# Keys and values of an attention block projected through 128 latent numbers instead of by one joined weight, on one Trainium2 core

## The chip, the core and the metric

The kernel runs on one core of one Trainium2 chip. Its engines are TensorE (PE in the profile, with its weight loads shown apart as PEld), VectorE (DVE), ScalarE (ACT), GpSimd (POOL) and SyncE (SP, here only for transfers). The metric is the time of one execution on the device, in microseconds (us); the time given is the median of several executions.

## The reference, cut to what matters

Sixteen images are cut into 36 patches of 16 x 16 x 3 numbers and projected to 256 numbers each; with a class token, an embedding of positions and a layer norm they make 37 tokens per image. 77 text tokens are put behind them, so each of the 16 samples has 114 tokens of 256 numbers. An attention block and a feed-forward block with ternary weights follow. The attention, cut:

```
h   = concat([tok(x), txt], axis=1)            # 16 x 114 x 256
z   = layernorm(h)
k_eff = (W_dq.T @ W_uq.T @ W_uk)               # 256 x 128, per head 16 x 128
v_eff = (W_uv.T @ W_o.T)                       # 128 x 256
c_kv  = z @ W_dkv.T                            # 114 x 128 per sample: shared by keys and values
q     = z @ W_dq.T @ W_uq.T                    # 16 heads of 16
att   = softmax(causal((q @ k_eff) @ c_kv.T / sqrt(16)))
y     = (att @ c_kv) @ v_eff
h     = h + y
h     = h + ffn(layernorm(h))                  # gate, up (256 -> 1024), silu, product, down
```

All that bears on the change is that the keys of all heads are c_kv times a 128 x 256 matrix and the values are c_kv times another one, where c_kv is z (256 numbers per token) times W_dkv.T.

## The kernel before, in words

The 16 samples are worked in 8 pairs (`PAIRS`), with x = 0 and 1 inside a pair. Each engine has one list of instructions, written out by hand, and the lists meet only through semaphores. An `iteration(i)` on each engine holds the attention of pair i and, woven into it, the feed-forward of pair i-1 and the rest of that of pair i-2. Iterations 0, 1 and 7 are written out, 2 to 6 are a loop with the same body. An iteration has two halves, one for each sample of the pair. I call the half with x = 0 the first half and that with x = 1 the second.

**Set-up.** PE first multiplies the small weight matrices (L1136 to L1158). `w_qkv` (128 partitions x 2 blocks of 128 x 768) gets the joined query weight W_dq.T W_uq.T (times 1/4) in its first 256 columns; `kv_eff` (128 x 512) gets the key and the value matrix on the latent side (L1151 to L1156); and two matmuls of 512 columns with `dkv_sb` (W_dkv) make from it the joined weights of keys and values on the 256 input numbers (L1157, L1158), which ACT copies to the last 512 columns of `w_qkv` (L508, L510). After that PE waits for the normalized tokens of pair 0, transposes them (`transpose_xn`, L966), and projects queries (`project_q(0)`) and keys (`project(S_ps[:, 0], 1, s_k_ps)`, L1162).

**Each pair.** `transpose_xn(i)` turns the normalized tokens of both samples (2 x 114 columns) into bank M0; ACT copies them to `xnT` (L514). `project_q` and `project_k` (both L977) each make 2 output halves of 128 partitions x 228 columns, each summed over 2 blocks of the 256 inputs: 4 matmuls of 228 columns each, into bank M1. `project_v` (L994) makes the values token by token, 2 samples x 2 input blocks: 4 matmuls of 256 columns, into M0. All of these are in 32-bit floats, and the profile shows two records for each such matmul. ACT copies queries to `qT` (L520), keys twice to `kT` with a mask for even and odd heads (L525), values to `vone` (L530).

**Order on PE in iteration i** (the instructions between which the change falls), first half: the last `transpose_y` of the pair before (L1080), `scores` (L1022, L1012, L1029), `transpose_hid(i-2, 1)` (L1126), `project_v(i)`, `gate(i-1, 0, 0)` (L1105), `down(i-2, 1)` (L1133), `scores_T(i, 0)` (L1038, which waits for DVE's row maxima L704), `transpose_max` (L1048, bank M0), `up` (L1119), `gate`, `add_max` (L1054), `up`, `values` (L1068, bank M0). Second half: `scores(i, 1)`, `transpose_y`, `transpose_xn(i+1)` (L970), `transpose_hid(i-1, 0)`, `project_q(i+1)`, `transpose_fx(i-1, 1)` (L1093), `down(i-1, 0)`, `gate(i-1, 1, 0)`, `transpose_max(i, 1)`, `scores_T(i, 1)`, `up`, `add_max`, `gate(i-1, 1, 1)`, `up`, `project_k(i+1)`, `values(i, 1)`, `transpose_fx(i, 0)`, `transpose_y(i, 1)`.

**Order on ACT**, second half: copy of `xnT` (L514), of the turned hidden numbers `hT` (L563), of `fxT` (L549), tanh (`th`, L555), copy of the maxima `maxT` (L535), copy of `qT`, tanh, the two exponentials of 912 columns (`prob`, L540), the two copies of `kT`, copy of `yT` (L545), `fxT`, and the scaling `hq` (L559). In the first half the copies of `hT` (L563) and of the values (`vone`, L530) come first. In iteration 0 the rounding of the feed-forward weights (L572) is in ACT's list too, and two token embeddings (L960) are in PE's.

**DVE and POOL** are not touched. The row maxima of the first half (L704, two of 912 columns) come behind the attention output of the sample before, its residual on POOL (L404) and layer-norm statistics (L720, L726).

The two lines that say how keys are projected before:

```
mm = pe.matmul(bank[:, f * 2 * T:(f + 1) * 2 * T], w_qkv[:, k, s * E + f * P:s * E + (f + 1) * P],
               xnT[:, k], start=k == 0, stop=k == EK - 1)          # for f in 2 halves, k in 2 blocks
```

Of the kernel before, what the change touches and what calls it, by code (L numbers as in the profile page):

```python
# [29 lines left out]
P = 128  # L30
# [7 lines left out]
T = IMG + TXT  # L38
# [33 lines left out]
def fusion_kernel(nc, patches, txt, tok_w, tok_rows, w_query, w_attn, w_gateT, w_upT, w_downT, identity,  # L72
                  consts, out):
    with ExitStack() as ctx:
# [32 lines left out]
        w_qkv = sb("w_qkv", [P, EK, 3 * E])  # L107
# [32 lines left out]
        xnT = sb("xnT", [P, EK, 2 * T])  # L140
        halves = sb("halves", [P, 2])
# [74 lines left out]
        wkv_ps = sem("wkv_ps")  # L216
        wkv_sb = sem("wkv_sb")
# [22 lines left out]
        s_xnT = sem("s_xnT")  # L240
        s_q_ps = sem("s_q_ps")
# [240 lines left out]
        def _(act):  # L482
# [18 lines left out]
            act.activation(w_qkv[:, :, 0:E], G_ps[:].rearrange("p (k e) -> p k e", k=EK), ACT.Copy,  # L501
                           scale=HS ** -0.5).then_inc(wq_sb, 1)
            act.wait_ge(const_ps, 1)
            act.copy(const_h[:], S_ps[:, 1, 0:WIDE + 2 * ROW + 2 * T]).then_inc(set_const, 1)
            act.wait_ge(keff_ps, 1)
            act.copy(kv_eff[:], G_ps[:]).then_inc(keff_sb, 1)
            act.wait_ge(wkv_ps, 1)
            act.copy(w_qkv[:, 0, E:3 * E], U_ps[:]).then_inc(wkv_sb, 1)  # L508
            act.wait_ge(wkv_ps, 2)
            act.copy(w_qkv[:, 1, E:3 * E], G_ps[:]).then_inc(wkv_sb, 1)  # L510

            def evac_xnT(i):
                act.wait_ge(s_xnT_ps, i + 1)
                act.copy(xnT[:].rearrange("p k t -> p (k t)"), M0[:, 0:EK * 2 * T]).then_inc(s_xnT, 1)  # L514

# [58 lines left out]
            def iteration(i, last=False):  # L574
                first, second = i is 0, i is 1
                if not (first or second):
                    evac_hT(i - 2, 1)
                if not first:
                    evac_v(i)
                    tanh(i - 1, 0, 0)  # L580
                evac_max(i, 0)
                if not first:
                    tanh(i - 1, 0, 1)
                exp(i, 0)
                if first:
                    evac_v(i)
                evac_yT(i, 0)
                if first:
                    round_weights(0, wg_f)
                if not first:  # L590
                    quant(i - 1, 0)

                if not last:
                    evac_xnT(i + 1)
                if not first:
                    evac_hT(i - 1, 0)
                    evac_fxT(i - 1, 1)
                    tanh(i - 1, 1, 0)
                if first:
                    evac_q(i + 1)  # L600
                    round_weights(1, wu_f)
                evac_max(i, 1)
                if not (first or last):
                    evac_q(i + 1)
                if not first:
                    tanh(i - 1, 1, 1)
                exp(i, 1)
                if not last:
                    evac_k(i + 1)
                evac_yT(i, 1)  # L610
                evac_fxT(i, 0)
                if first:
                    round_weights(2, wd_f)
                if not first:
                    quant(i - 1, 1)

            evac_xnT(0)
            evac_q(0)
# [323 lines left out]
        def _(pe):  # L942
# [31 lines left out]
            def project(bank, s, done):  # L974
                for f in range(HALVES):
                    for k in range(EK):
                        mm = pe.matmul(bank[:, f * 2 * T:(f + 1) * 2 * T], w_qkv[:, k, s * E + f * P:s * E + (f + 1) * P],  # L977
                                       xnT[:, k], start=k == 0, stop=k == EK - 1)
                mm.then_inc(done, 1)

            def project_q(i):
                pe.wait_ge(s_xnT, i + 1)
                if i is not 0:
                    pe.wait_ge(s_y, i * 2 - 1)
                project(M1, 0, s_q_ps)

            def project_k(i):
                pe.wait_ge(s_q, i + 1)
                project(M1, 1, s_k_ps)

            def project_v(i):
                for x in range(2):
                    for k in range(EK):
                        mm = pe.matmul(M0[0:T, x * E:(x + 1) * E], xnT[:, k, x * T:(x + 1) * T],  # L994
                                       w_qkv[:, k, 2 * E:3 * E], start=k == 0, stop=k == EK - 1)
                mm.then_inc(s_v_ps, 1)
# [46 lines left out]
            def transpose_max(i, x):  # L1043
                pe.wait_ge(s_nmp, (i * 2 + x) * 2 + 2)
                if x == 0 and i is not 0:
                    pe.wait_ge(s_v, i + 1)
                for c in range(HPB):
# [100 lines left out]
            embed(0)  # L1148
            pe.wait_ge(wq_sb, 2)
            pe.wait_ge(ld_attn, N_ATTN)  # L1150
# [4 lines left out]
            mm.then_inc(keff_ps, 1)  # L1155
            pe.wait_ge(keff_sb, 1)  # L1156
            for k, ps in enumerate((U_ps, G_ps)):  # L1157
                pe.matmul(ps[:], dkv_sb[:, k * P:(k + 1) * P], kv_eff[:], start=True, stop=True).then_inc(wkv_ps, 1)  # L1158
            transpose_xn(0)
            project_q(0)  # L1160
            pe.wait_ge(wkv_sb, 2)
            project(S_ps[:, 0], 1, s_k_ps)  # L1162

            def iteration(i, last=False):
# [47 lines left out]
                if not last:  # L1212
                    project_q(i + 1)
# [4 lines left out]
                transpose_max(i, 1)  # L1218
# [103 lines left out]
```

## Time and profile before

| what | value |
|---|---|
| median of 3 runs | 279.3 us (278.95, 279.3, 281.14) |
| profiled execution, its own time | 277.63 us |
| span in the profile | 275.8 us |
| around the span | 1.83 us |
| busiest engine in the page | PE, 223.2 us, 81% of the span |

The profile shows one execution. Its times are from the start of the span. PE's busy time is made of pipelined matmuls whose ends are modelled. A row of the timeline merges neighbouring instructions of one line; in brackets stands how long the engine was idle before, and what released it.
### The profile page before, as it was taken

To read this page: it belongs to the slowest core of one execution; us is meant where nothing else is said; L and a number is where in the kernel's file an instruction comes from. 1 tells how busy PE (TensorE), PEld (TensorE's weight loads), DVE (VectorE), ACT (ScalarE), POOL (GpSimd) and SP (SyncE) were. 2 spreads that over 40 slices of the span, in tenths; PEclk is the share of its full clock that TensorE was granted. 3 is DMA by queue.
4 is the path that set the end of the run, shared out by engine and by line. 5 is a ranking of instruction groups with operands and counts; after the bars stand their busy time and mean duration, and the time that the engine had idled before them with its cause. 6 is when DMAs were issued, how large, how long until landed. Compare 5 with 4: busy or idle time off the path is not lost.

```text
span 275.8 us, 7240 instructions
## 1 busy us (share of the span) xinstructions
PE 223.2 (81%) x2795; PEld 165.8 (60%) x2795; DVE 187.3 (68%) x411; ACT 137.9 (50%) x198; POOL 70.8 (26%) x211
## 2 busy tenths in 40 slices
PE   3396784598966999899989989998999899877625
PEld 3164562485744868486767657684776777554415
DVE  0132389614877587877896787878769977777871
ACT  2113743441352275657565664846575566556541
POOL 3011025402441322232323142232323221231300
PEclk9999998769999799999999999999999999999977
DMA  7996610000000010000000000000000000000001
GB/s 222 331 380 203 193 35 0 1 2 12 18 7 17 8 29 2 21 19 0 17 0 17 0 17 0 17 0 17 17 0 17 0 17 2 19 17 4 17 0 35
DMA packets 8835, 11.92 MB, mean 43 GB/s; under 512 B 1396, under 2 KB 6804, under 8 KB 8818
## 3 DMA queue, kind: packets, MB, share of 16 engines
q1 hardware_dynamic: 8225, 11.42, 13.0%
q10 hardware_dynamic: 593, 0.26, 0.4%
q8 instruction: 11, 0.18, 0.3%
q14 instruction: 6, 0.05, 0.1%
HBM read 9.36 MB, written 1.87 MB: 41 GB/s over the span
## 4 chain that ended last, share of the span: by engine, by line
PE 53%; DVE 20%; ACT 15%; issue 5%; DMA 3%; POOL 2%; ACTq 1%; DVEq 0%; POOLq 0%
PE M L977 7%; PE S_ps L1038 5%; PE GU_ps L1126 5%; PE GU_ps L1105 5%; PE GU_ps L1133 5%; ACT prob L540 4%; PE M L994 4%; DVE hs L767 4%; ACT th L555 4%; PE GU_ps L960 3%; DMA ident_h<-consts 3%; DVE hid L761 3%; ACT kT L525 3%; PE GU_ps L1119 3%; PE M L960 3%
## 5 line engine op out<-in xcount | busy, mean ns | idle before, releaser
L704 DVE TENSOR_REDUCE nmax<-S_ps 114x8 f32<-114x912 f32 x32 | 33.9, 1100 | 7.5 <-PE S_ps L1029 7.5
L977 PE MATMUL M<-xnT,w_qkv 128*128 128x228 f32 x120 | 30.6, 405 | 3.0 <-ACT xnT L514 3.0
L555 ACT ACTIVATE th<-GU_ps,xs 114x512 f32<-114x512 f32 x29 | 19.9, 687 | 21.1 <-PE GU_ps L1105 21.1
L977 PEld LDWEIGHTS M<-xnT,w_qkv 128*128 128x128 f32 x120 | 25.2, 217 | 6.1 <-ACT xnT L514 3.4
L540 ACT ACTIVATE prob<-S_ps 114x912 f32<-114x912 f32 x32 | 27.9, 928 | 1.2 <-PE S_ps L1054 1.2
L404 POOL TENSOR_TENSOR h<-h,y 114x256 f32 (+1 forms) x16 | 11.6, 727 | 60.7 <-DVE y L712 60.7
L755 DVE SCALAR_TENSOR_TENSOR ga<-th,GU_ps 114x512 f32<-114x512 f32 x29 | 19.9, 685 | 5.0 <-ACT th L555 4.9
L559 ACT ACTIVATE hq<-hid,hs 114x1024 f32<-114x1024 f32 x16 | 18.4, 1150 | 9.6 <-DVE hs L777 8.9
L1068 PE MATMUL M<-prob,vone 114*32 114x114 f32 x512 | 17.5, 266 | 6.9 <-ACT prob L540 6.3
L761 DVE TENSOR_TENSOR hid<-ga,GU_ps 114x512 f32<-114x512 f32 x29 | 19.9, 688 | 4.3 <-PE GU_ps L1119 2.6
L563 ACT ACTIVATE hT<-GU_ps 128x912 bf16<-128x912 f32 x15 | 14.0, 930 | 14.3 <-PE GU_ps L1126 14.3
L1068 PEld LDWEIGHTS M<-prob,vone 114*32 114x32 f32 x512 | 11.4, 109 | 14.8 <-ACT prob L540 11.2
L767 DVE TENSOR_REDUCE hs<-hid 114x1 f32<-114x1024 f32 x16 | 19.5, 1219 | 0.5
L1126 PE MATMUL GU_ps<-ident,hq 114*128 114x114 f32 x120 | 16.0, 281 | 3.4 <-ACT hq L559 3.4
L1119 PE MATMUL GU_ps<-wu,fxT 128*114 128x512 bf16 x58 | 18.2, 396 | 0.1
L1105 PE MATMUL GU_ps<-wg,fxT 128*114 128x512 bf16 x58 | 17.6, 384 | 0.0
L1038 PE MATMUL S_ps<-qT,kT 32*114 32x114 f32 x512 | 17.1, 269 | 0.0
L1126 PEld LDWEIGHTS GU_ps<-ident,hq 114*128 114x128 f32 x120 | 13.2, 150 | 5.8 <-ACT hq L559 3.9
L1133 PE MATMUL GU_ps<-wd,hT 128*114 128x256 bf16 x120 | 15.8, 275 | 1.0 <-ACT hT L563 1.0
L545 ACT COPY yT<-M 128x456 f32<-128x456 f32 x16 | 8.8, 549 | 15.3 <-PE M L1068 15.3
L1029 PE MATMUL S_ps<-kT,qT 32*114 32x228 f32 x256 | 16.1, 367 | 0.0
L398 POOL TENSOR_TENSOR nmax_p<-nmax,ones 114x16 bf16<-114x16 f32 x16 | 5.6, 349 | 40.3 <-DVE nmax L704 40.3
(156 smaller groups left out, 446.4 us busy)
## 6 DMA issues: line engine op xcount, KB each, us to landing
pat<-patches SPq DMA_DIRECT2D x8, 303.0 KB, 8.6
out<-res SPq DMA_DIRECT2D x16, 112.0 KB
h<-txt SPq DMA_DIRECT2D x1, 1078.0 KB
wg_f<-w_gateT SPq DMA_DIRECT2D x1, 1024.0 KB, 11.0
wu_f<-w_upT SPq DMA_DIRECT2D x1, 1024.0 KB, 13.0
wd_f<-w_downT SPq DMA_DIRECT2D x1, 1024.0 KB, 15.4
w_emb<-tok_w SPq DMA_DIRECT2D x1, 768.0 KB, 7.2
attn<-w_attn SPq DMA_DIRECT2D x1, 640.0 KB, 9.1
```

Source lines behind the costliest of these rows:

```text
L540: act.activation(prob[0:T, 2 * n:2 * n + 2].rearrange("p g c t -> p g (c t)"), S_ps[0:T, 2 * n:2 * n + 2, 0:4 * T], ACT.Exp).then_inc(s_pr ...
L555: act.activation(th[0:T, x, n], banks[n][0][0:T], ACT.Tanh, scale=xs[0:T, x, 2:3]).then_inc(s_th, 1)
L704: dve.tensor_reduce(nmax[0:T, p * 2 * HPB:(p + 1) * 2 * HPB].rearrange("p (j c) -> p j c", j=2), S_ps[0:T, p * 2:p * 2 + 2, 0:HPB * T].rea ...
L761: dve.tensor_tensor(hid[0:T, x, n * HALF:(n + 1) * HALF], ga[0:T, x, n], banks[n][1][0:T], ALU.mult).then_inc(s_hid, 1)
L767: dve.tensor_reduce(hs[0:T, x, 0:1], hid[0:T, x], AX_X, ALU.max, apply_absolute_value=True).then_inc(s_hs, 1)
L977: mm = pe.matmul(bank[:, f * 2 * T:(f + 1) * 2 * T], w_qkv[:, k, s * E + f * P:s * E + (f + 1) * P], xnT[:, k], start=k == 0, stop=k == EK ...
L1038: mm = pe.matmul(S_ps[0:T, j, c * T:(c + 1) * T], kT[row(j), c % 2, c // 2, x * T:(x + 1) * T], qT[row(j), c // 2, x * T:(x + 1) * T], sta ...
L1068: mm = pe.matmul(YT_ps[at:at + COL, hd // HPB], vone[0:T, x, hd], prob[0:T, hd % 8 // 2, hd // 8 * 2 + hd % 2], start=True, stop=True)
L1105: mm = pe.matmul(banks[n][0][0:T], fxT[:, x, k], wg[:, k, n * HALF:(n + 1) * HALF], start=k == 0, stop=k == EK - 1)
L1119: mm = pe.matmul(banks[n][1][0:T], fxT[:, x, k], wu[:, k, n * HALF:(n + 1) * HALF], start=k == 0, stop=k == EK - 1)
L1126: mm = pe.transpose(turned(banks)[:, k // (IK // 2), k % (IK // 2)], hq[0:T, x, k * P:(k + 1) * P], ident[0:T, 0:T])
L1133: mm = pe.matmul(bank[0:T, 0:E], hT[:, x, k], wd[:, k], start=k == 0, stop=k == IK - 1)
```

## The change

The weight `w_qkv` is replaced by `w_q` (queries alone) and `dkvT`, the turned W_dkv. The set-up no longer joins W_dkv with `kv_eff`: PE turns `dkv_sb` in two transposes into U_ps ahead of the `kv_eff` matmuls, and ACT copies 256 columns to `dkvT`; two matmuls of 512 columns and two copies of 512 columns are gone. For each pair a new step `project_lat` makes the 128 latent numbers of 228 tokens with 2 matmuls of 228 columns into M0, ahead of `project_q`, and ACT copies them to `latT` (`evac_lat`, 128 x 228) between the copy of `hT` and that of `fxT`. `project_k` then has 2 matmuls of 228 columns instead of 4, `project_v` 2 of 256 columns instead of 4, both with `latT` and `kv_eff`. New waits: `project_k` for `latT`, `transpose_max(i, 1)` for `latT` of the next pair, since it writes the same bank M0. The wait of `project_q` for `xnT` moves to `project_lat`.

```diff
@@ set-up on ACT
             act.wait_ge(const_ps, 1)
             act.copy(const_h[:], S_ps[:, 1, 0:WIDE + 2 * ROW + 2 * T]).then_inc(set_const, 1)
+            act.wait_ge(dkvT_ps, 1)
+            act.copy(dkvT[:].rearrange("p k e -> p (k e)"), U_ps[:, 0:EK * LAT]).then_inc(dkvT_sb, 1)
             act.wait_ge(keff_ps, 1)
             act.copy(kv_eff[:], G_ps[:]).then_inc(keff_sb, 1)
-            act.wait_ge(wkv_ps, 1)
-            act.copy(w_qkv[:, 0, E:3 * E], U_ps[:]).then_inc(wkv_sb, 1)
-            act.wait_ge(wkv_ps, 2)
-            act.copy(w_qkv[:, 1, E:3 * E], G_ps[:]).then_inc(wkv_sb, 1)
...
+            def evac_lat(i):
+                act.wait_ge(s_lat_ps, i + 1)
+                act.copy(latT[:], M0[:, 0:2 * T]).then_inc(s_lat, 1)
@@ ACT, second half of an iteration
                 if not first:
                     evac_hT(i - 1, 0)
+                if not last:
+                    evac_lat(i + 1)
+                if not first:
                     evac_fxT(i - 1, 1)
                     tanh(i - 1, 1, 0)
...
             evac_xnT(0)
+            evac_lat(0)
             evac_q(0)
@@ PE
-            def project(bank, s, done):
+            def project_lat(i):
+                pe.wait_ge(s_xnT, i + 1)
+                for k in range(EK):
+                    mm = pe.matmul(M0[:, 0:2 * T], dkvT[:, k], xnT[:, k], start=k == 0, stop=k == EK - 1)
+                mm.then_inc(s_lat_ps, 1)
+
+            def project_q(i):
+                if i is not 0:
+                    pe.wait_ge(s_y, i * 2 - 1)
                 for f in range(HALVES):
                     for k in range(EK):
...
+                        mm = pe.matmul(M1[:, f * 2 * T:(f + 1) * 2 * T], w_q[:, k, f * P:(f + 1) * P], xnT[:, k],
+                                       start=k == 0, stop=k == EK - 1)
+                mm.then_inc(s_q_ps, 1)
+
+            def project_k(i, bank=M1):
+                pe.wait_ge(s_lat, i + 1)
+                if bank is M1:
+                    pe.wait_ge(s_q, i + 1)
+                for f in range(HALVES):
+                    mm = pe.matmul(bank[:, f * 2 * T:(f + 1) * 2 * T], kv_eff[:, f * P:(f + 1) * P], latT[:],
+                                   start=True, stop=True)
+                mm.then_inc(s_k_ps, 1)
...
             def project_v(i):
                 for x in range(2):
-                    for k in range(EK):
-                        mm = pe.matmul(M0[0:T, x * E:(x + 1) * E], xnT[:, k, x * T:(x + 1) * T],
-                                       w_qkv[:, k, 2 * E:3 * E], start=k == 0, stop=k == EK - 1)
+                    mm = pe.matmul(M0[0:T, x * E:(x + 1) * E], latT[:, x * T:(x + 1) * T], kv_eff[:, E:2 * E],
+                                   start=True, stop=True)
                 mm.then_inc(s_v_ps, 1)
...
             def transpose_max(i, x, last=False):
...
+                if x == 1 and not last:
+                    pe.wait_ge(s_lat, i + 2)
@@ set-up on PE
             embed(0)
+            pe.wait_ge(ld_attn, N_ATTN)
+            pe.wait_ge(wq_sb, 1)
+            for k in range(EK):
+                mm = pe.transpose(U_ps[:, k * LAT:(k + 1) * LAT], dkv_sb[:, k * P:(k + 1) * P], ident[:])
+            mm.then_inc(dkvT_ps, 1)
             pe.wait_ge(wq_sb, 2)
...
             mm.then_inc(keff_ps, 1)
+            transpose_xn(0)
+            pe.wait_ge(dkvT_sb, 1)
+            project_lat(0)
+            project_q(0)
             pe.wait_ge(keff_sb, 1)
-            for k, ps in enumerate((U_ps, G_ps)):
-                pe.matmul(ps[:], dkv_sb[:, k * P:(k + 1) * P], kv_eff[:], start=True, stop=True).then_inc(wkv_ps, 1)
-            transpose_xn(0)
-            project_q(0)
-            pe.wait_ge(wkv_sb, 2)
-            project(S_ps[:, 0], 1, s_k_ps)
+            project_k(0, S_ps[:, 0])
@@ PE, second half of an iteration
                 if not last:
+                    project_lat(i + 1)
                     project_q(i + 1)
```

## Rows read from the trace of the kernel before

**Rows 1.** The page, part 1: busy us of each engine.

```profile
PE 223.2 (81%) x2795; PEld 165.8 (60%) x2795; DVE 187.3 (68%) x411; ACT 137.9 (50%) x198; POOL 70.8 (26%) x211
```

**Rows 2.** Chain of waits from 150 to 180 us: start us, us, engine, tile, line.

```profile
153.75 0.65 PE M L1080 x4
...
156.65 1.73 PE M L994 x8
...
168.78 1.73 PE M L977 x8
...
174.92 0.69 ACT th L555
175.61 1.64 ACT prob L540 x2
177.25 1.06 ACT kT L525 x2
...
178.87 0.65 PE M L1080 x4
```

**Rows 3.** Timeline, 156 to 160 us, first half of a loop iteration.

```profile
156.49 1.89 PE L994 MATMUL M<-w_qkv,xnT 128*114 128x256 f32 x8
156.69 0.93 ACT L563 ACTIVATE hT<-GU_ps 128x912 bf16<-128x912 f32 x1 [1.55 <-PE GU_ps L1126]
...
157.10 2.12 DVE L704 TENSOR_REDUCE nmax<-S_ps 114x8 f32<-114x912 f32 x2
...
158.22 0.59 PE L1105 MATMUL GU_ps<-wg,fxT 128*114 128x512 bf16 x2
...
158.65 1.04 PE L1133 MATMUL GU_ps<-wd,hT 128*114 128x256 bf16 x8
...
159.62 1.07 PE L1038 MATMUL S_ps<-qT,kT 32*114 32x114 f32 x32
```

**Rows 4.** Timeline, second half of the same iteration.

```profile
168.81 0.93 ACT L563 ACTIVATE hT<-GU_ps 128x912 bf16<-128x912 f32 x1 [0.24 <-PE GU_ps L1126]
...
170.74 0.36 ACT L549 ACTIVATE fxT<-GU_ps 128x228 bf16<-128x228 f32 x1 [1.00 <-PE GU_ps L1093]
...
175.24 1.70 PE L977 MATMUL M<-xnT,w_qkv 128*128 128x228 f32 x8
```

**Rows 5.** Timeline, first half of the last iteration.

```profile
232.03 0.93 ACT L563 ACTIVATE hT<-GU_ps 128x912 bf16<-128x912 f32 x1 [1.55 <-PE GU_ps L1126]
232.04 2.12 DVE L704 TENSOR_REDUCE nmax<-S_ps 114x8 f32<-114x912 f32 x2
...
233.56 0.59 PE L1105 MATMUL GU_ps<-wg,fxT 128*114 128x512 bf16 x2
...
234.96 1.07 PE L1038 MATMUL S_ps<-qT,kT 32*114 32x114 f32 x32
```

**Rows 6.** Timeline of the set-up.

```profile
18.64 1.03 PE L1154 MATMUL GU_ps<-attn 128*128 128x256 f32 x4
...
20.34 1.98 PE L1158 MATMUL GU_ps<-kv_eff,attn 128*128 128x512 f32 x4 [0.68 <-ACT kv_eff L506]
...
23.82 0.61 PE L970 MATMUL M<-ident,xn 114*128 114x114 f32 x4 [1.50 <-DVE xn L695]
...
28.51 1.17 ACT L525 ACTIVATE kT<-S_ps,halves 128x456 f32<-128x456 f32 x2 [1.07 <-PE S_ps L977]
```

**Rows 7.** Windows: stretch, its length, busy us of each engine, then PEclk.

```profile
80.00:82.00 2.00, 0.09 (x1) 0.12 (x2) 1.93 (x5) 0.81 (x1) 0.60 (x2) 1.00 0.00 0
...
88.00:90.00 2.00, 0.00 (x0) 0.00 (x0) 1.90 (x5) 0.00 (x0) 0.24 (x2) 1.00 0.01 1
...
92.00:94.00 2.00, 2.00 (x9) 1.83 (x8) 2.00 (x4) 0.93 (x1) 0.84 (x3) 0.50 0.00 0
```

**Rows 8.** Timeline, second half of iteration 0.

```profile
47.24 3.30 PE L977 MATMUL M<-xnT,w_qkv 128*128 128x228 f32 x8 [2.35 <-ACT xnT L514]
...
55.35 3.41 PE L977 MATMUL M<-xnT,w_qkv 128*128 128x228 f32 x8
```

More of the change, by code:

```diff
@@ L106, in fusion_kernel @@
         kv_eff = sb("kv_eff", [P, 2 * E])
-        w_qkv = sb("w_qkv", [P, EK, 3 * E])
+        w_q = sb("w_q", [P, EK, E])
+        dkvT = sb("dkvT", [P, EK, LAT])
         wg_f = sb("wg_f", [P, EK * INNER])
@@ L140, in fusion_kernel @@
         xnT = sb("xnT", [P, EK, 2 * T])
+        latT = sb("latT", [P, 2 * T])
         halves = sb("halves", [P, 2])
@@ L215, in fusion_kernel @@
         keff_sb = sem("keff_sb")
-        wkv_ps = sem("wkv_ps")
-        wkv_sb = sem("wkv_sb")
+        dkvT_ps = sem("dkvT_ps")
+        dkvT_sb = sem("dkvT_sb")
         wabs = sem("wabs")
@@ L240, in fusion_kernel @@
         s_xnT = sem("s_xnT")
+        s_lat_ps = sem("s_lat_ps")
+        s_lat = sem("s_lat")
         s_q_ps = sem("s_q_ps")
@@ L500, in _ @@
             act.wait_ge(wq_ps, 2)
-            act.activation(w_qkv[:, :, 0:E], G_ps[:].rearrange("p (k e) -> p k e", k=EK), ACT.Copy,
+            act.activation(w_q[:], G_ps[:].rearrange("p (k e) -> p k e", k=EK), ACT.Copy,
                            scale=HS ** -0.5).then_inc(wq_sb, 1)
@@ L972, in transpose_xn @@
                 mm.then_inc(s_xnT_ps, 1)
-            def project(bank, s, done):
+            def project_lat(i):
[6 more added lines that the diff above has]
+                    pe.wait_ge(s_y, i * 2 - 1)
                 for f in range(HALVES):
                     for k in range(EK):
[L977 to L989, printed above, removed]
+                        mm = pe.matmul(M1[:, f * 2 * T:(f + 1) * 2 * T], w_q[:, k, f * P:(f + 1) * P], xnT[:, k],
[9 more added lines that the diff above has]
+                mm.then_inc(s_k_ps, 1)
             def project_v(i):
                 for x in range(2):
-                    for k in range(EK):
-                        mm = pe.matmul(M0[0:T, x * E:(x + 1) * E], xnT[:, k, x * T:(x + 1) * T],
-                                       w_qkv[:, k, 2 * E:3 * E], start=k == 0, stop=k == EK - 1)
+                    mm = pe.matmul(M0[0:T, x * E:(x + 1) * E], latT[:, x * T:(x + 1) * T], kv_eff[:, E:2 * E],
+                                   start=True, stop=True)
                 mm.then_inc(s_v_ps, 1)
@@ L1041, in scores_T, with transpose_max @@
                 mask_chunks(1)
-            def transpose_max(i, x):
+            def transpose_max(i, x, last=False):
                 pe.wait_ge(s_nmp, (i * 2 + x) * 2 + 2)
@@ L1148, in _ @@
             embed(0)
+            pe.wait_ge(ld_attn, N_ATTN)
[3 more added lines that the diff above has]
+            mm.then_inc(dkvT_ps, 1)
             pe.wait_ge(wq_sb, 2)
-            pe.wait_ge(ld_attn, N_ATTN)
             for k in range(EK):
@@ L1217, in iteration @@
                     gate(i - 1, 1, 0)
-                transpose_max(i, 1)
+                transpose_max(i, 1, last)
                 scores_T(i, 1)
```

## The prediction

> **What bounds the kernel now.** I read the busy shares first. PE is busy for 223.2 of 275.8 us and nothing else comes near [rows 1], so a change that lets PE do less looks good on this view. But a share is an average, and PE waits for ACT and DVE at some places in every pair. So the second view is the chain of waits, for one pair of the loop [rows 2]. From one `transpose_y` of the second sample (153.75) to the next (178.87) it takes 25.12 us, and the chain has stretches of two kinds. PE carries it through the projections: the values at 156.65 (1.73 us for eight records, which are 4 matmuls) and the queries at 168.78 (1.73 us for eight). From 174.92 on ACT carries it: tanh, two exponentials, the two key copies, the copy of yT, and PE starts again at 178.87. The projection of the keys, 175.24 to 176.94 [rows 4], is not in the chain: it lies under the exponentials, and the key copy that reads it starts only at 177.25, when ACT is through with them. The third view is the timeline of both halves, for what is late next.
>
> **The price of one step.** In the chain eight records of a projection cost 1.73 us, so four cost 0.86 [rows 2]. That includes the drain of a run's last matmul; records put behind others in the same stream cost a little less. I take 0.80 us for the added `project_lat` (bounds 0.75 and 0.86), and 0.86 for the half that `project_v` loses, because its columns are 256 against 228. The whole PE ledger per pair is +0.80 (latent), -0.80 (keys), -0.86 (values). What matters is where each lies.
>
> **Keys, second half: worth nothing.** They would end about 0.8 us sooner, but ACT copies them after both exponentials. The exponentials begin after a tanh, which waits for the gate matmul ahead of `project_k`. What hides the saving is ACT's 1.64 us of exponentials from 175.61 [rows 2]; `values` wait for the same exponentials. Without that cover it would be worth 0.8 us.
>
> **Latent step, second half: costs its full 0.80 us.** It goes in at 168.78, into a stretch in which PE carries the chain without a gap to 174.92 [rows 2]; all PE work behind it (queries, `transpose_fx`, down, gate, maxima, scores, up, gate) comes 0.80 us later, and with it tanh and all of ACT's chain. ACT's added copy is 128 x 228; the nearest row, the copy of fxT at the same size, takes 0.36 us (170.74, idle 1.00 before it). The copy of hT ends at 169.74 and the latent matmuls at about 169.6 [rows 4]. So the latent copy runs from 169.74 to about 170.15, and the fxT copy behind it, whose input comes 0.80 later now, waits for it not at all. ACT's idle time hides the copy; uncovered it would cost 0.36 to 0.55 (bounds: nothing, and half of the 1.17 us that two 456-column copies take in [rows 6]). The new waits of `project_k` (from 176.0 on) and of the transposed maxima (after 172) find `latT` done two or more us before. Queued behind those waits would be scores, up and gate. The second half: +0.80, bounds +0.75 and +0.86.
>
> **Values, first half: worth 0.30 of 0.86 us.** With 4 records fewer, `gate` could start at 158.22 - 0.86 = 157.36, but it writes the bank that ACT empties with the hT copy, to 156.69 + 0.93 = 157.62 [rows 3]. So gate starts at about 157.7, down 0.43 later (the distance 158.22 to 158.65), and 0.97 later (158.65 to 159.62) the second scores could start: 159.1. They wait for the row maxima, which end at 157.10 + 2.12 = 159.22 and hang on DVE and POOL, not on the values. So they start at 159.3 instead of 159.62: 0.30 gained, bounds 0.20 and 0.40. From there to the transposes of the next pair's tokens PE, ACT and DVE hand on without a reserve, so it stays. In the last iteration DVE has one statistic fewer: the maxima end at 234.16, and the hT copy at 232.96 is what ends the wait. Gate starts at 233.05 instead of 233.56 and the scores at 234.45 instead of 234.96 [rows 5]: 0.50 gained.
>
> **How many of each.** The full pattern stands in iterations 2 to 6. Values gain there 5 x 0.30 and in the last one 0.50: -2.0 us. In iterations 0 and 1 other work covers them (token embeddings, weight rounding): 0. The latent step costs 0.80 in iterations 1 to 6: +4.8 us. In iteration 1 it stands in a stretch at the low clock (0.50 in the window from 92 to 94 us [rows 7]); since the clock came back there by itself, the added records mostly run after that and I keep 0.80 for it (upper bound 1.65, half of the 3.30 us below). In iteration 0 queries and keys both run at the low clock: eight records take 3.30 and 3.41 us [rows 8]. There keys are on the chain, as the embeddings follow on PE. The latent step adds 0.8 to 1.65 and the keys give back 0.8 to 1.7: I take -0.4, bounds -0.9 and +0.9.
>
> **Set-up: the work removed was hidden, the hole costs.** The joined weights (20.34 to 22.32, 1.98 us) lie in a wait for the normalized tokens, which come at 23.82 by DVE and POOL [rows 6]. Taking them out makes nothing earlier. The two transposes of W_dkv add about 0.45 us before 19.67, also hidden in that wait. The projections behind the tokens are 4 + 8 + 4 records instead of 8 + 8. So at equal clock the set-up changes by 0 (bounds -0.2 and +0.4). But PE is now idle from about 20.1 to 23.8, 3.7 us in one piece, where it had 1.5 us. The row from 88 to 90 us shows PE without work, and 92 to 94 shows the clock at 0.50 behind it; behind an almost idle 80 to 82 the clock stayed at 1.00 [rows 7]. The hole in [rows 8] (2.35 us, another a little before) had the low clock behind it too. 3.7 us is longer than any of these, so I expect the clock to drop to 1.2 GHz around the time the tokens come. Transposes (0.4 to 0.6 us) and 16 records (twice 1.73) then cost up to twice their time: up to +3.7 if all of it is at the low clock; if it comes back after some 2.6 us of that work, +1.3. I take +2.0. All that follows hangs on the first keys (28.51 [rows 6]), so this delay reaches the end.
>
> The Trainium skill, "TensorE: Matmul & The Clock Gate", Part 1 (The HAM clock gate), calls the throttled level the default, which only activity of PE lifts, and so speaks against emptying a stretch of PE's that was hidden anyway. By that rule the set-up loses time by work taken away, by the rows of the other holes here likewise. Counting work alone, the sum would be 2.0 us less; that is the second rival below.
>
> **The sum.** +4.8 - 2.0 - 0.4 + 2.0 = +4.4 us. Against the profiled execution's own 277.63 us (275.8 span and 1.83 around it) that is 282.0 us. That execution was 1.7 us faster than the median of the runs shown, 279.3; on that median the same sum gives 283.7 us, which is what I predict: 1.6% slower. I keep to its own range of 281.8 to 286.5: both bounds of the latent step (-0.3, +0.4, and 0.85 more at the low clock), of the values (+-0.5), of iteration 0 and of the set-up (1.3 to 3.7).
>
> **Rivals.**
> *PE's total decides.* If PE at 81% were the limit everywhere, each pair would lose 0.86 us of work: 7 x 0.86 = 6 us, and with 0.5 for waits that appear, 273.8 us. It speaks for this that PE is busy with few gaps in the loop. Against it: the chain leaves PE for ACT from 174.92 to 178.87 in each pair, and the keys' half lies in that part. The place that decides is the stretch from 168.78: this case needs some 0.8 us of waiting on PE between there and 174.92 that the latent step could fill, and the chain shows none [rows 2]. With a reserve of over 0.5 there the sign of the sum turns. 0.09.
> *No drop of the clock in the set-up.* All as forecast but for the +2.0: 281.7 us. For it: the clock stayed up through one hole of over 2 us [rows 7]. Against it: this hole is longer. 0.19.
> *ACT as a new bound.* If the latent copy came late, behind the hT copy and ahead of fxT, and pushed fxT, gate and tanh by another 0.5 us in each of 7 pairs: +3.5 on the sum, 287.2 us. Against it: 1.00 us of idle time before fxT and 0.24 before hT [rows 4]. 0.10.
>
> **How the numbers follow.** The forecast has 0.62. The range of 280.6 to 287.0 holds the forecast and most of the two cases beside it, and leaves out PE's total and the far ends. About 1% (2.8 us) is what a measurement of this kernel can tell from no change. Slower by more, over 282.1: nearly all of the forecast (0.58), the ACT case (0.10) and a third of the case without a drop (0.05), 0.73. Within 1%: 0.18. Faster: 0.09.
>
> **What would show it in the profile after.** The loop's period goes from 25.12 to about 25.6 us. The queries start 0.8 us later after the turned tokens; the gap of PE before `values` in the second half grows, and the keys end nearly 1.7 us before ACT copies them. In the first half PE waits for the row maxima before the second scores. In the set-up PE is idle from 20.1 to 23.8, PEclk shows 0.50 in some window between 23 and 30 us, and the first key copies start at 30 to 31 instead of 28.51. I am wrong if the period stays at or under 25.1 (the latent step was covered), if it is over 26 (a wait came in), or if PEclk is 1.00 all through the set-up with the first key copies at 28.5.

## The result, and the profile after

The changed kernel took 281.35 us in the median of 20 executions (279.38 to 285.96), the kernel before 278.92 us (277.72 to 281.36, 20 executions). The ratio is 1.0067, 95% interval 1.004 to 1.0094: slower by 0.7%, or 1.9 us. It leaves out executions more than 1.5% above the fastest of the same kernel, five of the changed one (284.5 to 286.0 us, mean granted clock 0.922 against 0.937 to 0.957 in its others), which is why the medians stand further apart, by 2.4 us. The forecast was +4.4 us on 279.3. The direction was right, the size was more than twice the measured one. The profiled execution of the changed kernel took 280.93 us (span 279.1), 3.30 us more than that of before (277.63).

First the shares. They answer to [rows 1]: PE is busy 3.5 us less than before, though the span is 3.3 us longer, so all of PE's saved work went into waiting.

The page of the kernel after, part 1 and the clock row of part 2; then the clock row of before:

```profile
PE 219.7 (79%) x2761; PEld 160.7 (58%) x2761; DVE 186.8 (67%) x411; ACT 139.5 (50%) x205; POOL 70.7 (25%) x211
...
PEclk9996898699999799999999999999999999999777
```

```profile
PEclk9999998769999799999999999999999999999977
```

The fourth and fifth digits of the clock row (21 to 35 us) show a low clock that the set-up did not have before; the ninth digit, 6 before, is 9. I cut both executions at the same instructions: the first copy of the keys, then `transpose_y` of the first sample in iteration 1, then that of the second sample at the end of iterations 1, 6 and 7, then the end.

| stretch | before, us | after, us | difference | forecast |
|---|---|---|---|---|
| start to first key copies | 28.51 | 31.34 | +2.83 | +2.0 |
| to transpose_y, first sample of iteration 1 | 61.67 | 59.34 | -2.33 | -0.4 |
| to the end of iteration 1 | 13.34 | 14.11 | +0.77 | +0.8 |
| five iterations of the loop | 125.58 | 127.35 | +1.77 | +2.5 |
| last iteration | 24.09 | 23.65 | -0.44 | -0.5 |
| tail | 22.61 | 23.31 | +0.70 | 0 |

The sum is +3.30. In the table the second line stands out. I take the stretches in order.

**Set-up.** Timeline of the kernel after (answers to [rows 6]):

```profile
19.06 1.03 PE L1176 MATMUL GU_ps<-attn 128*128 128x256 f32 x4
...
24.02 1.02 PE L980 MATMUL M<-ident,xn 114*128 114x114 f32 x4 [3.93 <-DVE xn L705]
...
27.41 3.06 PE L995 MATMUL M<-xnT,w_q 128*128 128x228 f32 x8
...
31.34 1.17 ACT L531 ACTIVATE kT<-S_ps,halves 128x456 f32<-128x456 f32 x2 [0.30 <-PE S_ps L1004]
```

PE waited 3.93 us for the tokens (the set-up's last weight matmuls end at 20.09), where it waited 1.50 before. Eight records of the queries now took 3.06 us; before, 1.73 us was their price at full clock [rows 2]. The windows show the granted clock (last but two columns):

```profile
20.00:22.00 2.00, 0.09 (x1) 0.00 (x0) 1.78 (x6) 0.59 (x1) 0.00 (x0) 1.00 1.02 375
22.00:24.00 2.00, 0.00 (x0) 0.00 (x0) 0.87 (x3) 0.00 (x0) 0.90 (x2) 0.83 0.30 113
...
26.00:28.00 2.00, 2.00 (x6) 1.78 (x7) 0.00 (x0) 0.34 (x1) 0.00 (x0) 0.50 0.75 261
...
30.00:32.00 2.00, 1.24 (x6) 0.83 (x5) 0.00 (x0) 1.20 (x3) 0.00 (x0) 0.96 0.37 80
```

PE did next to nothing in the windows from 20 to 24 us (0.09 and 0.00 us), and in the second of them the clock fell (mean 0.83). The transposes, the latent step and nearly all of the queries ran at 1.2 GHz. From the tokens' transposes to the first key copy it is 7.32 us, against 28.51 - 23.82 = 4.69 before [rows 6]: 2.63 of the 2.83 us. The other 0.20 us is that the tokens came later in this execution.

**Iteration 0.** Timeline (answers to [rows 8]):

```profile
50.07 1.89 PE L987 MATMUL M<-xnT,dkvT 128*128 128x228 f32 x4 [1.99 <-ACT xnT L516]
...
58.83 0.41 PE L1072 MATMUL S_ps<-maxT,const_h 32*114 32x456 bf16 x4 [2.84 <-ACT maxT L541]
59.17 1.04 PE L1004 MATMUL M<-latT,kv_eff 128*128 128x228 f32 x4
60.04 2.75 PE L970 MATMUL GU_ps<-w_emb,pat 128*111 128x256 f32 x12
```

The latent step and the queries ran at the low clock, as the queries did before. But at 59.17 the keys took 1.04 us at full clock; before they took 3.41 us at the low one, and the embedding behind them 3.74 where it takes 2.75 now. The windows between show why it is strange:

```profile
54.00:56.00 2.00, 1.99 (x55) 1.65 (x53) 0.73 (x3) 0.09 (x1) 0.84 (x5) 0.99 0.01 4
56.00:58.00 2.00, 0.00 (x0) 0.00 (x0) 0.00 (x0) 2.00 (x2) 0.00 (x0) 1.00 0.00 0
58.00:60.00 2.00, 1.17 (x8) 0.96 (x9) 1.58 (x2) 1.49 (x3) 0.00 (x0) 1.00 0.00 0
```

PE stood still here for 2.84 us ahead of `add_max`, and the clock stayed. The kernel before had the same hole, also 2.84 us long, but there the clock fell within it. Its timeline and windows:

```profile
54.78 0.64 PE L1054 MATMUL S_ps<-maxT,const_h 32*114 32x456 bf16 x4 [2.84 <-ACT maxT L535]
...
58.55 3.74 PE L960 MATMUL GU_ps<-w_emb,pat 128*111 128x256 f32 x12
```

```profile
52.00:54.00 2.00, 0.00 (x0) 0.00 (x0) 0.52 (x2) 2.00 (x2) 0.56 (x3) 0.93 0.02 4
54.00:56.00 2.00, 1.22 (x6) 0.78 (x7) 1.63 (x2) 1.26 (x3) 0.00 (x0) 0.50 0.00 0
```

By the windows from 46 to 62 us the kernel before spent about 10.2 us of this iteration at the low clock, in two stretches, and the kernel after 6.8 us in one.

**The loop.** Timeline of the first half of a loop iteration (answers to [rows 3]):

```profile
158.47 1.03 PE L1010 MATMUL M<-kv_eff,latT 128*114 128x256 f32 x4
...
158.67 0.93 ACT L569 ACTIVATE hT<-GU_ps 128x912 bf16<-128x912 f32 x1 [1.55 <-PE GU_ps L1144]
...
159.08 2.12 DVE L714 TENSOR_REDUCE nmax<-S_ps 114x8 f32<-114x912 f32 x2
...
159.75 0.61 PE L1123 MATMUL GU_ps<-wg,fxT 128*114 128x512 bf16 x2 [0.25 <-ACT hT L569]
...
161.25 0.89 PEld L1054 LDWEIGHTS S_ps<-qT,kT 32*114 32x114 f32 x32 [0.27 <-DVE nmax L714]
161.26 1.07 PE L1054 MATMUL S_ps<-qT,kT 32*114 32x114 f32 x32
```

Both waits of the prediction are named in brackets: gate waits for the copy of hT, then the second scores (their weight load, on PEld) for the row maxima, which end at 161.20. Counted from `transpose_y` (155.74) the scores start at 5.52 us, before at 159.62 - 153.75 = 5.87: 0.35 gained.

Second half, the chain of waits (answers to [rows 2]):

```profile
170.41 0.89 PE M L987 x4
171.30 1.54 PE M L995 x8
172.84 0.20 PE GU_ps L1111 x2
...
177.26 0.69 ACT th L561
177.95 1.64 ACT prob L546 x2
179.59 1.06 ACT kT L531 x2
180.65 0.44 ACT yT L551
...
181.21 0.65 PE M L1098 x4
```

The period is 181.21 - 155.74 = 25.47 us, +0.35. With 0.35 gained in the first half the second lost 0.70. ACT's own row says that its added copy, and the wait for it, hold nobody up:

```profile
171.34 0.35 ACT L520 COPY latT<-M 128x228 f32<-128x228 f32 x1
...
173.08 0.36 ACT L555 ACTIVATE fxT<-GU_ps 128x228 bf16<-128x228 f32 x1 [1.39 <-PE GU_ps L1111]
...
177.57 0.93 PE L1004 MATMUL M<-latT,kv_eff 128*128 128x228 f32 x4
...
178.82 0.60 PE L1086 MATMUL M<-prob,vone 114*32 114x114 f32 x16 [0.32 <-ACT prob L546]
```

ACT is still idle for 1.39 us before fxT. The last row is the saved half of the keys: it has turned into PE waiting for the exponentials.

### The profile page after: what moved, and what is told of

The parts are those of the page before. It is cut to its first block, busy times and chain, and to the rows that moved or that the text cites. A ratio compares the mean times of both kernels' runs of the same rounds, so it can differ in the third digit from the quotient of the medians.

```text
span 279.1 us, 7193 instructions
## 1 busy us (share of the span) xinstructions
PE 219.7 (79%) x2761; PEld 160.7 (58%) x2761; DVE 186.8 (67%) x411; ACT 139.5 (50%) x205; POOL 70.7 (25%) x211
## 4 chain that ended last, share of the span: by engine, by line
PE 52%; DVE 18%; ACT 17%; issue 5%; DMA 3%; POOL 2%; ACTq 1%; DVEq 0%; POOLq 0%
PE S_ps L1054 6%; PE M L995 5%; PE GU_ps L1144 5%; PE GU_ps L1123 5%; PE GU_ps L1151 5%; ACT prob L546 4%; ACT th L561 4%; DVE hs L777 4%; PE M L987 3%; DMA ident_h<-consts 3%; PE GU_ps L970 3%; ACT kT L531 3%; ACT hT L569 3%; PE M L970 3%; PE GU_ps L1137 3%
## 5 line engine op out<-in xcount | busy, mean ns | idle before, releaser
L1086 PE MATMUL M<-prob,vone 114*32 114x114 f32 x512 | 18.5, 266 | 10.6 <-ACT prob L546 9.5
L795 DVE SCALAR_TENSOR_TENSOR res<-GU_ps,hs,h 114x256 f32<-114x256 f32 x15 | 7.2, 478 | 15.9 <-PE GU_ps L1151 15.9
L995 PE MATMUL M<-xnT,w_q 128*128 128x228 f32 x64 | 16.3, 407 | 0.0
L1054 PEld LDWEIGHTS S_ps<-qT,kT 32*114 32x114 f32 x512 | 14.2, 174 | 3.0 <-DVE nmax L714 1.7
## 6 DMA issues: line engine op xcount, KB each, us to landing
wu_f<-w_upT SPq DMA_DIRECT2D x1, 1024.0 KB, 13.5
```

Source lines behind the costliest of these rows:

```text
L995: mm = pe.matmul(M1[:, f * 2 * T:(f + 1) * 2 * T], w_q[:, k, f * P:(f + 1) * P], xnT[:, k], start=k == 0, stop=k == EK - 1)
L1054: mm = pe.matmul(S_ps[0:T, j, c * T:(c + 1) * T], kT[row(j), c % 2, c // 2, x * T:(x + 1) * T], qT[row(j), c // 2, x * T:(x + 1) * T], sta ...
L1086: mm = pe.matmul(YT_ps[at:at + COL, hd // HPB], vone[0:T, x, hd], prob[0:T, hd % 8 // 2, hd // 8 * 2 + hd % 2], start=True, stop=True)
```

## The experiments

Four theories stand against one another. A: the loop's cost is the latent step on PE's stretch less a little for the values, the keys give nothing. B: PE's total work decides. C: the set-up's loss and iteration 0's gain are the clock's. D: they come from the order of the new steps.

**e1: PE kept busy in the set-up of the kernel after.**

```diff
             mm.then_inc(keff_ps, 1)
+            pe.wait_ge(keff_sb, 1)
+            for k, ps in enumerate((U_ps, G_ps)):
+                pe.matmul(ps[:], dkv_sb[:, k * P:(k + 1) * P], kv_eff[:], start=True, stop=True)
             transpose_xn(0)
```

> The kernel after, with two matmuls of 512 columns into a free bank in the set-up, at the place where the joined weights were made; nothing reads their result. Theory (the hole of 4 us in the set-up lets the clock drop and costs 2.6 us there): PEclk stays at 1.00 up to 40 us, the first key copies start at 28.5 to 28.8 instead of 31.34, and the low-clock stretch in iteration 0 comes back, so that much of the gain is lost again: at 90 us the kernel stands 0 to 0.5 us beside the kernel before. Rival (the set-up is later by the order of the latent step and its copy, not by the clock): first key copies still at 31.

Timeline of this kernel:

```profile
22.93 0.61 PE L980 MATMUL M<-ident,xn 114*128 114x114 f32 x4 [1.28 <-DVE xn L705]
24.26 1.01 PE L987 MATMUL M<-xnT,dkvT 128*128 128x228 f32 x4 [0.72 <-ACT xnT L516]
25.10 1.70 PE L995 MATMUL M<-xnT,w_q 128*128 128x228 f32 x8
...
27.68 1.17 ACT L531 ACTIVATE kT<-S_ps,halves 128x456 f32<-128x456 f32 x2 [0.30 <-PE S_ps L1004]
```

The clock reads 1.00 in all windows from 20 to 28 us, the eight records of the queries took 1.70 us, and from the tokens' transposes to the keys it is 4.75 us (7.32 without the filler, 4.69 in the kernel before). C holds for the set-up, D falls there: with the latent step in place the set-up costs 0.06 us more. The key copies came even earlier than expected, because the tokens did. From there to `transpose_y` of iteration 1 (88.27) it took 60.59 us, 1.25 more than in the kernel after, so half of the 2.3 us was given back: the clock held through the hole of iteration 0 but fell 1.6 us behind it (0.58 in the window from 56 to 58 us), and an embedding took 4.44 us where it took 2.75. The median was 278.93 us (10 executions) beside 278.74 for the kernel before in the same session. The ratio that belongs to it, 1.0129 (1.005 to 1.0208), rests on two executions of before (273.68 and 277.22 us), so the total does not show by itself what the filler is worth; the stretches do.

**e2: the joined weights not made, in the kernel before.** The two matmuls and ACT's waits for them are taken out, the copies stay. So the weights of keys and values are other numbers.

```diff
-            for k, ps in enumerate((U_ps, G_ps)):
-                pe.matmul(ps[:], dkv_sb[:, k * P:(k + 1) * P], kv_eff[:], start=True, stop=True).then_inc(wkv_ps, 1)
```

> The kernel before without the two matmuls that join W_dkv with the key and value matrices; the copies stay, so the weights of keys and values are other numbers. Theory (clock): PE idle from 19.7 to 23.8, PEclk 0.50 behind it, first key copies at 30.5 to 31.5 instead of 28.51, though work was only taken away. As iteration 0 is moved by this, its own low stretch may shift or go. Rival (order of the latent step): 28.5, and no change of the time.

Timeline:

```profile
23.65 0.99 PE L967 MATMUL M<-ident,xn 114*128 114x114 f32 x4 [4.25 <-DVE xn L692]
25.27 3.41 PE L974 MATMUL M<-xnT,w_qkv 128*128 128x228 f32 x8 [0.63 <-ACT xnT L511]
...
31.16 1.17 ACT L522 ACTIVATE kT<-S_ps,halves 128x456 f32<-128x456 f32 x2 [1.90 <-PE S_ps L974]
```

7.51 us from transposes to keys instead of 4.69. The median is 281.82 us against 278.74 in the same session, ratio 1.0108 (1.0061 to 1.0155). So 2 us of matmuls fewer, in an otherwise unchanged order of work, makes this kernel slower by about 3 us in the medians (4 executions). That shows C for the set-up from the other side. Behind the set-up the stretches moved both ways: 60.85 us to `transpose_y` of iteration 1 against 61.67, 11.77 in iteration 1 against 13.34, and 25.70 in the last iteration against 24.09.

**e3 and e4: values twice, keys twice, in the kernel after.** Each puts the number of matmuls back to that of before, without bringing back the old weights: `for x in (0, 1, 0, 1)` in `project_v`; `for f in list(range(HALVES)) * 2` in `project_k`.

> The kernel after with the value matmuls issued twice (4 instead of 2). Theory (halving the values was worth 0.35 us per pair, the rest lies under the hT copy and the row maxima): the loop's period goes from 25.47 to 25.82 us. Rival (it was worth its full 0.86 us): 26.3. Rival (worth nothing): 25.47.

> The kernel after with the key matmuls issued twice (4 instead of 2). Theory (they lie under ACT's exponentials): the loop's period stays 25.47 us, within 0.05. Rival (PE's total work decides): 26.25.

With the values twice the period is 185.37 - 159.56 = 25.81 us: the values' half is worth 0.34 us. With the keys twice it is 181.21 - 155.73 = 25.48 us: the keys' half is worth nothing. A holds, B falls. Each ran once, in 286.99 us with the values twice and 281.73 us with the keys twice; neither total says what the half is worth, because the low clock lay elsewhere. Chain of waits of the kernel with the keys twice:

```profile
155.73 0.65 PE M L1098 x4
...
206.69 0.65 PE M L1098 x4
```

These are two periods, 50.96 us. With the values twice the clock fell in the hole of iteration 0 as it did in the kernel before, though the second half of that iteration has the list of instructions of the kernel after. Timeline of that run:

```profile
60.74 0.64 PE L1072 MATMUL S_ps<-maxT,const_h 32*114 32x456 bf16 x4 [2.84 <-ACT maxT L541]
61.30 1.89 PE L1004 MATMUL M<-latT,kv_eff 128*128 128x228 f32 x4
```

The keys took 1.89 us where they take 1.04 at full clock, and from the `transpose_y` of the first sample of iteration 0 to that of the second it took 27.33 us (24.47 in the kernel after, 26.55 in the kernel before).

**e5: no latent step from pair 1 on.** `project_lat(i + 1)`, its copy on ACT and the waits on it are out; all pairs use the latent numbers of pair 0, so their keys and values are other numbers.

> The kernel after without the latent step from pair 1 on: no project_lat, no copy of latT, the latent numbers of pair 0 serve all pairs, so keys and values of pairs 1 to 7 are wrong numbers at the same cost. Theory (the step costs 0.70 us of PE's stretch in the second half): the loop's period goes from 25.47 to 24.77 us. Rival (part of it is ACT's copy or the wait on it): a period under 24.6. Rival (the step was hidden): 25.4.

The period is 179.58 - 154.80 = 24.78 us. The step costs 0.69 us per pair with everything that belongs to it. The rows put 0.70 on PE, so nothing is left for ACT's copy or a wait. This run took 278.71 us, and its clock, too, fell in the hole of iteration 0 (0.56 in the window from 58 to 60 us, keys 1.89 us).

**e8: two filler matmuls in iteration 0 of the kernel before.** U_ps is free there, and `filler(bank, n)` issues n matmuls of 512 columns in 32-bit floats whose result nothing reads.

```diff
                     up(i - 1, 1, 0)
+                if first:
+                    pe.wait_ge(s_embn, 2)
+                    filler(U_ps, 2)
                 add_max(i, 1)
```

> The kernel before with 2 such matmuls only in the hole ahead of the add of the maxima in iteration 0. Theory (the clock fell in that hole before, and not after; that gave the kernel after its 2.3 us back between 31 and 90 us): keys and the third embedding run at full clock, and transpose_y of iteration 1 starts about 3 us earlier than 90.18; 276 to 277 us in most runs. Rival (the gain came from the halved keys themselves): transpose_y at 90.2, no change.

Timeline:

```profile
55.25 0.41 PE L1058 MATMUL S_ps<-maxT,const_h 32*114 32x456 bf16 x4 [0.93 <-ACT maxT L535]
55.58 1.81 PE L977 MATMUL M<-xnT,w_qkv 128*128 128x228 f32 x8
57.23 2.75 PE L960 MATMUL GU_ps<-w_emb,pat 128*111 128x256 f32 x12
```

The eight records of the keys took 1.81 us instead of 3.41, the embedding 2.75 instead of 3.74. `transpose_y` of iteration 1 started at 87.88, 2.30 us sooner than in the kernel before, or 2.59 us sooner counted from the first key copies (28.80). The median is 275.33 us (10 executions) against 278.78; the ratio, 0.9948 (0.9898 to 0.9997), rests on five executions of before, one at 274.11. So 2.6 us of the profiled kernel before hung on the clock behind this one hole, with 8 key records in place; the medians differ by 3.45.

**e6 and e7: fillers in all long holes, in both kernels.** 3 matmuls of 512 columns with the query weights in the wait for the constants; `filler` 1 and 2 about `transpose_xn(1)`, 2 ahead of `add_max(0, 1)`, 2 ahead of `transpose_y(1, 0)`, 2 ahead of each of the two `transpose_hid` of the tail; in e7 also the two of e1.

> The kernel before with matmuls whose result nothing reads, put into PE's long holes: 3 in the wait for the constants, 1 and 2 about the turned tokens of pair 1, 2 ahead of the add of the maxima in iteration 0, 2 ahead of transpose_y in iteration 1, 2 and 2 in the tail. Each has 512 columns in 32-bit floats. Theory (the low clock behind holes costs several us that the order of work doesn't show): PEclk 1.00 or nearly so after the first 10 us, no L977 at the low clock, 271 to 274 us and a smaller spread of the times. Rival (the fillers' own time eats what they save): 278 to 281.

> The kernel after with the same fillers, and two more in the hole of the set-up. Theory: at an undisturbed clock the change costs what its steps in the loop and in iterations 0, 1 and 7 cost: 6 latent steps of 0.70 less 5 values of 0.35 and 0.44 in the last iteration, +2.0 us, and up to 0.8 in iteration 0, where queries and keys no longer run at the low clock: 1.5 to 3 us above the filled kernel before. Rival (the change's cost was the clock alone): no difference to the filled kernel before.

The clock rows of the pages, first e6:

```profile
PEclk9999999999999999999999999999999999999889
```

then e7:

```profile
PEclk9999999999999999999999999999999999999999
```

Before the first recorded change of the clock (254 us in e6, none inside the span of e7) such a row reads 9 whatever the clock was; the records bear it out from the first embedding on, which took 2.83 us in both, against 4.27 in the kernel before, while PE's first matmuls, up to 7.4 us, are 0.43 us apart in all of these kernels, twice the full-clock spacing. The medians are 271.8 us (270.82 to 274.45) and 272.19 us (271.64 to 274.28), 6 executions each, against 278.78 for the kernel before; the ratios to it are 0.9852 (0.9745 to 0.9959) and 0.9875 (0.9779 to 0.9971). So both are faster than both kernels of the study, by about 7 us in the medians against the kernel before, with more work on PE. The two medians are 0.4 us apart, less than I expected and less than their spread can tell. The profiles can be compared by stretches, at equal clock up to the last `transpose_y`. From the start of the first embedding to the first keys: 13.84 us (e6) and 13.91 (e7). To `transpose_y` of iteration 1: 59.69 and 59.32. To the last `transpose_y`: 161.44 and 163.59. That is +0.07 - 0.37 + 2.15 = +1.85 us for the change's own steps, in the expected 1.5 to 3. The totals of the two profiled executions hide it (271.64 against 271.06 us), because in e7 the first embedding began 0.93 us earlier and the tail was 0.37 us shorter. The 2.15 is the table's +0.77 + 1.77 - 0.44 = 2.10 over again. The -0.37 is what the change's steps give in iteration 0 at full clock: 0.26 of it comes ahead of the first `transpose_y`, where half of the values is gone (13.37 us from the key copies in e6, 13.11 in e7; 13.37 and 13.12 in the two kernels of the study), and 0.12 in the second half.

**e9 and e10: both kernels once more.**

> The kernel after once more, for a second profile. Theory (whether the clock falls in the 2.8 us hole of iteration 0 is a matter of how that hole lies to the times at which the clock is set, so it differs between executions): PEclk low behind the hole of the set-up in any case, the loop's period 25.47 us, but the low stretches in iterations 0 and 1 may lie elsewhere, and the time from the first key copies to transpose_y of iteration 1 differs from 59.34 us by up to 3. Rival (it belongs to the order of the work): 59.3 again.

> The kernel before once more. Theory: the period stays 25.12 us, set-up at full clock behind the first embedding, and the time from the first key copies to transpose_y of iteration 1 differs from 61.67 us where the low stretches lie otherwise. Rival: 61.7 again.

The loop's periods are 25.47 and 25.12 again. From the first keys to `transpose_y` of iteration 1 it took 59.50 us (59.34 in the first profile) and 62.46 us (61.67). So the kernel after was quick there both times, the kernel before slow both times, which speaks for the rival of e9: the gain of iteration 0 is not a mere accident of one execution. But it doesn't belong to the order of work alone either, since e3 and e5 have the order of the kernel after and the clock fell in their hole. Windows of the kernel before, second profile:

```profile
54.00:58.00 4.00, 2.56 (x9) 2.00 (x10) 1.92 (x2) 3.14 (x4) 0.00 (x0) 0.62 0.00 0
58.00:62.00 4.00, 4.00 (x11) 3.07 (x11) 0.00 (x0) 1.17 (x2) 0.00 (x0) 0.52 0.02 4
...
92.00:96.00 4.00, 4.00 (x31) 3.67 (x30) 3.54 (x7) 1.83 (x3) 1.58 (x4) 1.00 0.02 4
```

Iteration 0 is slow again, but in iteration 1, where the first profile had 0.50 [rows 7], the clock stayed up this time, and that stretch took 11.77 us instead of 13.34. The same kernel's executions do differ by where the clock is low. Between the two second profiles iteration 1 differs by 2.34 us (11.77 and 14.11) and the tail by -0.2 (24.2 and 24.0 us), where the table has +0.77 and +0.70; with the holes filled iteration 1 takes 11.77 and 12.55 us. The change's own cost in iteration 1 is thus about 0.8 us, and the rest is where the clock is low.

**e11: the kernel after with two holes filled,** those of e1 and e8.

> The kernel after with the two matmuls in the hole of the set-up and two ahead of the add of the maxima in iteration 0: the counterpart of the kernel before with one filler (275.33 us). Theory (at equal clock the change costs 1.4 us by its own steps): 276 to 278 us, PEclk 1.00 behind both holes. Rival (a wait in the kernel after is worth more than its steps): over 279.

The median was 278.55 us (277.83 to 281.30, 10 executions), the kernel before 278.34 in that session, ratio 1.0017 (0.9981 to 1.0053). That is over the upper end that I had given for A and C together, and 3.2 us over e8, where the steps account for 1.85. Transposes to keys took 4.75 us, keys to `transpose_y` 59.26, and the period is 25.47, all as expected. The clock was full behind both filled holes (the queries behind the first took 1.70 us, the keys behind the second 1.04). It was at 0.50 from 46 to 52 us, between them, where PE waits for the tokens of pair 1 and no filler stands. In the profiles this kernel stands 4.24 us over e8. The loop with iterations 1 and 7 accounts for 2.1 of it, a first embedding that began 0.97 us later for 1.0 (it began between 11.8 and 13.5 us in the other profiles, at 14.00 here), the tail for 0.7 and the stretches up to `transpose_y` of iteration 1 for 0.5. Why the embedding began late is not shown.

## Why the prediction was right or wrong

*Keys worth nothing:* right, and shown (25.48 against 25.47 with the keys twice). The sign "nearly 1.7 us before ACT copies them" was a slip: the rows of before give 0.31 + 0.8 = 1.1, and 1.09 was measured (178.50 to 179.59).

*Values worth 0.30 of 0.86 us, 0.50 in the last iteration:* right in both waits, by name. Measured 0.35 from the rows, 0.34 by doubling, 0.44 in the last. That the values are worth nothing in iteration 0 was wrong by 0.26 us (e6 against e7).

*Latent step 0.80 us, bounds 0.75 and 0.86:* right in place, off in size and out of its own bounds: 0.70 by the rows, 0.69 by leaving it out. In the kernel after, the twelve records from 170.26 to 172.68 take 2.42 us; before, eight took 1.64 (168.70 to 170.34). So the four added records took 0.78, inside the bounds, but the first of them starts 1.23 us behind the tokens' transposes where it started 1.31 behind before, which gives 0.08 back. Over the loop this term and the values left +1.77 where I had +2.5.

*ACT's copy hidden, the waits on latT free:* right (1.39 us idle before fxT; nothing beside PE's cost in e5).

*Set-up: hole of 3.7 us drops the clock, +2.0, bounds 1.3 and 3.7:* right as a mechanism, shown from both sides by e1 and e2, measured 2.63 us in one stretch. The Trainium skill, "TensorE: Matmul & The Clock Gate", Part 1 (The HAM clock gate), has the throttled clock as the default that activity lifts; the trace agrees here, with 0.50 in the window from 26 to 28 us behind a wait of 3.93 us, and 0.96 in that from 30 to 32, after PE had worked again.

*Iteration 0: -0.4, bounds -0.9 and +0.9:* this is the step that failed. Measured -2.33. I had let queries, latent step and keys all run at the low clock, as in the rows of before, and weighed four added records against four saved ones. I did not ask whether the low stretches would still lie where they did once the set-up moved everything by 2 to 3 us. They did not: the hole of 2.84 us ended 4.05 us later (58.83 against 54.78), the clock stayed, and 6.8 us of the iteration lay at the low clock instead of 10.2. Of the 2.33 us, 0.37 is the change's own steps at full clock (e6 against e7), so the -0.4 of the forecast resembles it by luck, as it was reckoned at the low clock and without the values. The rest goes with the clock; e8 shows that taking the low clock from this place alone gives the kernel before 2.6 us.

*Iteration 1, +0.8:* measured +0.77 with the clock low in both kernels (13.34 and 14.11 us) and +0.78 with it full in both (11.77 and 12.55). In the second profiles it was low in one of them only, and the difference was 2.34.

*The tail, forecast 0:* +0.70. PEclk shows 7 in its last three digits, where it showed it in two before. In the second profiles the sign is the other way (24.2 before, 24.0 after), so I don't put this term down to the change; no run isolates it.

So of +4.4 us the terms of the profiled execution missed by 1.9 in iteration 0 and by 0.7 in the loop, and the set-up and the tail made up 1.5 of that. From 3.3 to the 2.4 us between the medians it is that the profiled execution of before was 1.3 us quicker than its median and that of after only 0.4, and the ratio's 1.9 us leaves out the five longest executions of the changed kernel. The forecast was put from one execution onto a median whose other members may have their low clock elsewhere: later executions of the kernel before had mean clocks of 0.938 to 0.973. The rival without a drop of the clock (281.7) was nearest in the number and wrong in its reason.

What stays open is why a hole of 2.84 us keeps the clock in one execution and not in another. The order of work alone doesn't decide it. In five profiles the clock fell within the hole; it had come back from the low level 1.6 us (kernel before), 1.0 (its second profile), 1.0 (e2), 1.6 (e3) and 0.9 us (e5) before the hole began. In three it stayed, having come back 2.0 us (kernel after), 1.8 (its second profile) and 2.3 us (e4) before; in e1 (2.4 us) it stayed through the hole and fell behind it. So it goes with how the hole lies to the clock's last change, in kernels of either order. No run moved the hole and nothing else, so this is what the profiles show together and not a tested cause.

## What to carry to other kernels

Work that lies in a wait costs nothing and may still be worth keeping: taking 2 us of idle matmuls out of the set-up made the kernel before slower, and fillers in its long waits made it about 7 us faster. Before a saving on the busiest engine is counted, look which part of it lies ahead of the instruction that ends the stretch; here half the keys were worth 0, half the values 0.35 of 0.86 us, and the added step 0.70 of the 0.78 that its records took. Where the clock is low in the profile of before, don't carry these stretches over as they stand: any shift ahead of them moves them, and then their cost is a range of its own, as wide as the whole low stretch.

## What the runs showed of the hardware that I had not expected

An idle stretch of PE of 2.84 us was followed by the clock at 0.50 in both profiles of the kernel before and by 1.00 in both of the kernel after; in two variants of the kernel after (e3, e5) it was again followed by the low clock, with key records of 1.89 us instead of 1.04. Matmuls that nothing reads, 1.98 us of them in a hole of 2.84 us (0.93 us of it left idle), were followed by the full clock (keys 1.81 us instead of 3.41). With the holes filled the recorded clock was 0.994 and 1.00 over the span, against 0.962 in the kernel before, where all three leave out what lay ahead of the first recorded change. That was worth 7 of 279 us, though in no profile was the clock low in the five iterations of the loop.
